# Feed-forward weights of an attention and spiking-FFN layer: cast by the DMA instead of by GpSimd

## What was changed

Each of the 64 weight pieces is loaded by one DMA that GpSimd issues, with an f32 source in HBM and the bf16 place in `AB1` or `AB2` as its destination. The staging slots, the casts and the semaphore `wcast` are gone. GpSimd starts when row tile 1 has landed (`x1`). It lets up to 12 to 16 pieces of W_fc be on their way: before every fourth piece it waits for the four that were issued 12 to 9 pieces before. TensorE waits for the pieces themselves. Sync loads row tiles 4 and 5 when W_fc pieces 20 to 23 have landed, tiles 6 and 7 when the last four have.

```diff
-            for i in range(32):
-                if i >= 8:
-                    sp.wait_ge(sem["wcast"], i - 7)
-                sp.dma_start(STG1[i % 8], Wfc_d[i // 4, i % 4]).then_inc(sem[f"w{i % 8}"], 16)
-                if i == 23:
-                    load_x(4)
-                    load_x(5)
-            load_x(6)
-            load_x(7)
-            for i in range(16):
-                sp.wait_ge(sem["wcast"], 32 + i - 7)
-                sp.dma_start(STG1[i % 8], Wpr_d[i]).then_inc(sem[f"w{i % 8}"], 16)
...
+            for gt in range(4, 8):
+                sp.wait_ge(sem["fc5" if gt < 6 else "fc7"], 64)
+                load_x(gt)
...
             for i in range(32):
-                po.wait_ge(sem[f"w{i % 8}"], 16 * (i // 8 + 1))
-                po.tensor_copy(fc_dst(i), STG1[i % 8]).then_inc(sem["wcast"], 1)
...
+                if i == 12:
+                    for r in range(4):
+                        po.wait_ge(sem[f"fa{r}"], 16)
+                elif i > 12 and i % 4 == 0:
+                    po.wait_ge(sem[f"fc{i // 4 - 3}"], 64)
+                po.dma_start(fc_dst(i), Wfc_d[i // 4, i % 4]).then_inc(sem[f"fa{i}" if i < 4 else f"fc{i // 4}"], 16)
+            for j in range(NJ):
+                if j % 4 == 0:
+                    po.wait_ge(sem[f"fc{5 + j // 4}" if j < 12 else f"pr{j - 9}"], 64 if j < 12 else 16)
+                po.dma_start(pr_dst(j), Wpr_d[j]).then_inc(sem[f"pr{j}"], 16)
...
             def first_hmm(j):
-                pe.wait_ge(sem["wcast"], 4 * (j // 4) + 4)
+                if j % 4 == 0:
+                    pe.wait_ge(sem[f"fc{j // 4}"], 64)
...
             def first_ymm(j, tiles):
-                pe.wait_ge(sem["wcast"], 32 + j + 1)
+                pe.wait_ge(sem[f"pr{j}"], 16)
```

More of the change, by code:

```diff
@@ L35 @@
 DIRECT = 26
[L36 to L48, removed]
 NC = NG - NJ
@@ L95 @@
 SILU_AT = {final_slot(2 * t) - (2 if t < 28 else 3): t for t in range(30)}
-DMA_SEMS = (["li", "lc"] + [f"x{i}" for i in range(8)] + [f"w{i}" for i in range(NSTG)] + [f"v{i}" for i in range(3)]
+DMA_SEMS = (["li", "lc"] + [f"x{i}" for i in range(8)] + [f"fa{i}" for i in range(4)] + [f"fc{q}" for q in range(1, 8)] + [f"pr{j}" for j in range(NJ)]
             + ["lw0", "lw1", "lw2", "lwk", "lq", "le", "lk0", "lk1", "lwt", "lf0", "lf1", "st_f0", "st_f1", "st_f2", "st_f3", "st_t0", "st_t1", "st_t2", "st_t3", "st_xn", "st_xt"]
@@ L100 @@
             + ["st_cnt0", "st_cnt1", "xf0", "xf1", "cr0", "cr1", "lx0", "lx1", "so0", "so1", "sot"])
-ENG_SEMS = ["wcast", "bias", "bn", "rstd", "norm", "tr", "trev", "trev_d", "xcp", "wqc", "qsc", "qsev", "ksc", "ksev", "pool",
+ENG_SEMS = ["bias", "bn", "rstd", "norm", "tr", "trev", "trev_d", "xcp", "wqc", "qsc", "qsev", "ksc", "ksev", "pool",
             "hmm", "relu", "sqr", "ymm", "y0", "yev_a", "yev_d", "spk", "pkw", "mmu", "mev", "cbm", "cbev", "pet", "dvt", "act",
@@ L214, in build_nc @@
                XSB[:, 0:1024], XSB[:, 1024:2048]]
-        STG1 = [AB2F[:, 8192 + i * 1024:8192 + (i + 1) * 1024] for i in range(8)]
-        STG2 = STG1 + [YS[:, 0:1024], YS[:, 1024:2048], RBH[:]]
         STGQ = [HRF[:, 6144:7168], HRF[:, 7168:8192], XS[:]]
@@ L434, in out_store @@
                 po.dma_start(out_d[t * 128:(t + 1) * 128, :], x_slot(t)).then_inc(sem[f"so{t % 2}"], 16)
+            po.wait_ge(sem["x1"], 16)
             for i in range(32):
-                po.wait_ge(sem[f"w{i % 8}"], 16 * (i // 8 + 1))
-                po.tensor_copy(fc_dst(i), STG1[i % 8]).then_inc(sem["wcast"], 1)
[L439 to L446, removed]
+                if i == 12:
[8 more added lines that the diff above has]
+                po.dma_start(pr_dst(j), Wpr_d[j]).then_inc(sem[f"pr{j}"], 16)
             for g in range(G0, NG):
@@ L509, in first_group @@
                 for r in range(4):
-                    pe.wait_ge(sem["wcast"], r + 1)
+                    pe.wait_ge(sem[f"fa{r}"], 16)
                     if r == 0:
```

## The program it belongs to

```python
x = hidden                                   # (8, 4096, 1024) f32
xn = layernorm(x)                            # (x - mean) / sqrt(var + 1e-5)
# attention part, 16 heads of 64
mixed_q, mixed_k = xn @ Wq + bq, xn @ Wk + bk
q_w = softmax((mixed_q @ Wqa + bqa) / 8, axis=seq)
pooled_q = sum over seq of q_w * mixed_q     # per head
mixed_qk = mixed_k * pooled_q
k_w = softmax((mixed_qk @ Wka + bka) / 8, axis=seq)
pooled_k = sum over seq of k_w * mixed_qk
s = (pooled_k * mixed_q) @ Wt + bt + mixed_q
# feed-forward part, 4096 hidden values
h = relu(xn @ W_fc.T) ** 2
y = h @ W_proj.T
mem = 0; n = 0
for _ in range(5):                           # spiking steps
    mem = 0.9 * mem + y - (mem > 1); n += (mem > 1)
out = x + s * silu(n / 5)
```

## Where the time went without the edit

| what | value |
|---|---|
| time, median of 3 (lowest, highest) | 1149.62 us (1147.42, 1151.53) |
| time of the profiled execution | 1150.07 us |
| its span, slowest core (all cores) | 1148.5 us (1142.2 to 1148.5) |
| granted TensorE clock, by core | 0.996 to 0.999 |
| TensorE busy | 1102.4 us, 96% |
| VectorE busy | 644.6 us, 56% |
| ScalarE busy | 301.1 us, 26% |
| GpSimd busy | 128.5 us, 11%, most of it before 130 us |
| chain that ended last | 93% TensorE, 3% VectorE, 2% issue, 1% DMA |
| the 32 casts of W_fc on GpSimd | 37.1 us, mean 1165 ns |
| W_fc, 32 loads of 512 KB | 11.5 us from issue to landing (median) |
| DMA queues by packets' bytes | Sync and others 124.31 MB, GpSimd's own queue 26.74 MB |

### Profiler output for the unedited kernel

How to read it: one execution, slowest core, us unless ns; L and a number is a source line. 1 busy time by engine, 2 the same in 40 slices (tenths; PEclk the granted TensorE clock), 3 DMA queues, 4 the chain that set the end, 5 groups by cost and what they waited for, 6 DMA issues and landing times.

```text
span 1148.5 us, 23997 instructions; the slowest of 8 cores (1142.2 to 1148.5 us)
## 1 busy us (share of the span) xinstructions
PE 1102.4 (96%) x8198; PEld 709.1 (62%) x8338; DVE 644.6 (56%) x1123; ACT 301.1 (26%) x713; POOL 128.5 (11%) x149
## 2 busy tenths in 40 slices
PE   3998999999999999999999999999999999999997
PEld 1443466677677677666767766777655555655663
DVE  4672077686767343654444375432475776875744
ACT  2330022434343321212121212223322222222221
POOL 2666230121000000000000000000010000000000
PEclk9998999999999999999999999999999999999999
DMA  8998651674433344103525301210355555554211
GB/s 258 324 338 281 228 210 64 228 232 174 171 143 140 102 135 160 47 11 103 174 81 162 127 11 51 97 47 1 102 211 184 193 202 186 193 181 166 74 56 56
DMA packets 53064, 169.55 MB, mean 148 GB/s; under 512 B 6338, under 2 KB 6466, under 8 KB 52434
## 3 DMA queue, kind: packets, MB, share of 16 engines
q1 hardware_dynamic: 40352, 124.31, 33.1%
q0 software_dynamic: 7552, 26.74, 6.1%
q10 hardware_dynamic: 5042, 16.96, 3.7%
HBM read 127.61 MB, written 40.37 MB: 146 GB/s over the span
## 4 chain that ended last, share of the span: by engine, by line
PE 93%; DVE 3%; issue 2%; DMA 1%; ACT 0%; DVEq 0%; SPq 0%; ACTq 0%
PE PS L558 33%; PE PS L570 33%; PE PS L708 9%; PE PS L538 5%; PE PS L525 3%; PE PS L679 2%; PE PS L496 1%; PE PS L597 1%; PE PS L645 1%; DVE SMF L988 1%; PE PS L664 1%; PE PS L516 1%; DMA X<-x 1%; DVE HR L1175 0%; PE PS L722 0%
## 5 line engine op out<-in xcount | busy, mean ns | idle before, releaser
L558 PE MATMUL PS<-XNF,AB 128*128 128x256 bf16 x3584 | 464.0, 273 | 0.0
L570 PE MATMUL PS<-AB,RBH 128*128 128x512 bf16 x1688 | 438.9, 379 | 6.7 <-issue 0.6
L558 PEld LDWEIGHTS PS<-XNF,AB 128*128 128x128 bf16 x3584 | 350.6, 98 | 134.3
L1201 DVE TENSOR_TENSOR RBH<-RBH 128x256 bf16<-128x256 f32 x448 | 194.5, 435 | 349.3 <-ACT RBH L946 347.0
L946 ACT ACTIVATE RBH<-PS 128x256 f32<-128x256 f32 x448 | 171.7, 384 | 664.9 <-PE PS L558 657.8
L570 PEld LDWEIGHTS PS<-AB,RBH 128*128 128x128 bf16 x1792 | 161.5, 97 | 135.4 <-issue 10.5
L1056 DVE SCALAR_TENSOR_TENSOR CNT<-YS,CNT 128x1024 bf16<-128x1024 f32 x104 | 127.4, 1225 | 0.0
L708 PE MATMUL PS<-HR 128*128 128x512 bf16 x482 | 114.7, 379 | 1.6
L708 PEld LDWEIGHTS PS<-HR 128*128 128x128 bf16 x512 | 49.9, 98 | 47.6 <-issue 0.5
L430 POOL DMA_DIRECT2D cnt_scratch<-CNT x22 | 11.9, 542 | 495.2 <-DVE CNT L1056 495.2
L538 PE MATMUL PS<-AB,HR 128*128 128x512 bf16 x250 | 57.4, 389 | 2.4 <-ACT X L827 1.1
(11 more groups left out here) (140 smaller groups left out, 654.7 us busy)
## 6 DMA issues: line engine op xcount, KB each, us to landing
X<-x SPq DMA_DIRECT2D x60, 512.0 KB, 4.3
AB<-Wfc SPq DMA_DIRECT2D x32, 512.0 KB, 11.5
out<-X POOLq DMA_DIRECT2D x30, 512.0 KB, 3.3
AB<-Wproj SPq DMA_DIRECT2D x26, 512.0 KB, 11.0
HR<-xn_scratch SPq DMA_DIRECT2D x16, 512.0 KB, 5.4
xtm_scratch<-XT ACTq DMA_DIRECT2D x13, 512.0 KB, 3.8
cnt_scratch<-CNT POOLq DMA_DIRECT2D x26, 256.0 KB, 3.2
HR<-cnt_scratch SPq DMA_DIRECT2D x26, 256.0 KB, 4.5
```

Source lines behind the costliest of these rows:

```text
L558: ins = pe.matmul(PS[4 + j % 2][:, 0:256], fc_cols(j, c), xnf(b)[:, c * 256:(c + 1) * 256], start=(c == 0), stop=(c == 7))
L570: ins = pe.matmul(PS[2 * t + nh][:], h2[:, t * 128:(t + 1) * 128], AB2[:, j * 1024 + nh * 512:j * 1024 + (nh + 1) * 512], start=(j == 0), ...
L1201: ve.tensor_mul(h2_slot(g), rr, rr).then_inc(sem["sqr"], 1)
```

## Expected

TensorE was taken as the bound, except where it waits for VectorE before 149 us. Savings of 3 us idle time, 1 us low clock and 1 to 2 us at the start sum to 5 to 6 us: 1144 us, range 1138 to 1175.

## Timing with the edit

Run time stayed within half a per cent, up by 0.16%.

The changed kernel takes 1151.08 us (median of 20 runs) and the kernel before 1148.79 us beside it. In some executions one die runs at a lower granted clock; ratios and means here leave those out. The ratio is 1.0016, with a 95% interval of 1.0008 to 1.0023: slower by about 1.8 us, where 5 to 6 us less had been forecast. By the mean over the eight cores, which depends less on the slowest one, the changed kernel's span is 1146.8 us (17 runs) and that of the kernel before 1144.9 us (16 runs, taken beside the experiments): 1.9 us more.

The account below looks back on a forecast made before the run.

Parts of the forecast that it names:

- From 149 us on nothing of the change acts there: From 149 us on the kernel was said to run at TensorE's own pace, untouched by the change.
- The sum: Whole kernel: less idle time and low clock between 67 and 95 us, plus an earlier start, 5 to 6 us less.
- 3 us of idle time and 1 us of clock from squares and norms without casts beside them: Between 67 and 95 us, VectorE's squares and norms nearer their shortest times without GpSimd's casts, saving TensorE these amounts.
- The idle term: Between 67 and 95 us, shorter squares and norms on VectorE were to save 3 us of TensorE's idle time.
- The clock term: Near the end of 70 to 100 us, low granted clock (mean 0.66) put at 2 us, one to be saved.
- The first loads 2 us sooner, 1 to 2 us of it to TensorE: At the start, weights held back until tile 1 is there; its load about 2 us sooner, 1 to 2 reaching TensorE.
- A casting DMA faster than 245 GB/s of source: Weight loads from about 10 to 147 us need 245 GB/s of source; a rate above that held somewhat likelier than not.
- The rival: Weight loads: casting DMA at 170 GB/s, kernel about 1205 us; at 230, 1155 us. Slower by over 0.3%: chance 0.34.

## Afterwards

### Why the prediction was wrong

**The main cause.** The changed kernel is 0.16% slower because GpSimd's closing drain grew by 3.9 us, more than the first stage gained. GpSimd issues 128 DMAs instead of 64, and its drain at the end of the program takes longer with more of them. It ended 5.32 us after GpSimd's last addition before and 9.23 us after it in the changed kernel, while Sync had seen the last store land and was done 5 us before the end. Three variants show that the DMAs do it. With 64 more DMAs of 128 bytes added to the kernel before, the drain ended after 10.55 us. With the changed kernel's weights in 19 DMAs instead of 64, same bytes and casts, it ended after 6.38 us. With 56 of the changed kernel's stores moved from GpSimd to Sync it ended after 5.97 us, and the kernel took 1149.26 us, no slower than before (ratio 0.9999, 0.9990 to 1.0008). 31 unused semaphores added to the kernel before left the drain at 5.32 us.

**"From 149 us on nothing of the change acts there": the step that failed.** It holds for the steady part, which takes 994 us in both kernels. It fails behind the last store, where the changed kernel spent 3.9 us more. The sum had no term for what the change does to the end of the program, though the change itself, DMAs issued by GpSimd, is what matters there. The kernel before showed where to look: its GpSimd drain of 7.6 us ended 1 us after Sync's, so it already set the end, and anything that lengthened it went into the time in full. What nothing in that one trace showed is that it grows with the number of DMAs. Of the some 7 us between the forecast of 5 to 6 us less and the measured 1.8 us more, the drain makes 3.9 and the clearing of 31 more semaphores 0.7; the rest are gains that were put too large.

**3 us of idle time and 1 us of clock from squares and norms without casts beside them: right in mechanism, too large.** The squares' mean on the slowest core fell from 1058 to 690 ns. With 44 casts put back in fours on GpSimd in the changed kernel, single squares took 5.3 us and the kernel 1176.6 us, so the casts are the cause. The Trainium skill bears on this in "SBUF — State Buffer", section "Who interferes with whom": a VectorE instruction with two SBUF inputs contends with a GpSimd instruction that reads SBUF, and the ports they share are an exclusive lock. The squares take both inputs from SBUF, and the trace agrees that they block: 0.69 us alone, up to 5.3 us beside four casts of 1.0 us each.

The idle term was read from the slowest core. There TensorE was idle for 2.8 us among the hidden chunks; by the median of the cores it was 0.7 us, and none is left after. In the stretch from the last hidden chunk to the steady part the idle time fell only from 4.7 to 3.9 us. That part is a chain of its own: statistics, norms and transposes of tiles 6 and 7 stand behind the last square, with or without casts.

The clock term came to little, though its price was about right. Behind that idle stretch the granted clock fell to its lower level, 1.2 GHz, on five of the eight cores in both kernels (mean from 85 to 100 us: 0.77 on two of them and 0.89 on three before, 0.77 on one and 0.89 on four after) and stayed full on the other three. In the changed kernel the three took 118.3 to 118.7 us from the first weights' matmul to the steady part, the five 120.5 to 122.0 us: by the medians the fall goes with 2.4 us. By the medians of all cores this part took 121.9 us before and 120.6 after, 1.3 us less where 4 were forecast.

**The first loads 2 us sooner, 1 to 2 us of it to TensorE: wrong.** Tile 1 took 7.2 us from its issue before and 6.6 us after (medians of the cores). Even these 0.6 us are no more than the spread between executions: with weight loads beside it tile 1 took 6.8 us in two others, and without them 6.5 to 7.1 us in three others. The clearing of 31 more semaphores, 6 more on TensorE's sequencer, put that issue 0.73 us later. Tile 1 landed at 11.5 and 11.7 us, the first weights' matmul began at 23.2 and 23.4 us. The weight loads were not what tile 1 waited for.

**A casting DMA faster than 245 GB/s of source: right.** Where almost only weights moved, casting DMAs wrote 167 GB/s of bf16, about 335 of source. The last piece landed at 125.2 us against 131.5 before (medians of the cores). The rival, a casting DMA so slow that the kernel takes 1155 to 1205 us, did not come about. The kernel did come out slower, to which the prediction gave a chance of 0.34, but not in this way.

**A price that the prediction left out.** Tiles 6 and 7 are now issued when the last W_fc piece has landed and share the engines with queued weights. By the median of the cores tile 7 landed at 82.7 us instead of 73.3, 2 us ahead of its statistics, on one core only 0.4 us ahead; no core of the profiled execution waited for it. With the weights in 19 DMAs it made VectorE wait on five cores, with the stores issued by Sync on three, for up to 1.9 us.

**What is left open.** In the mean over the cores the changed kernel takes 1.9 us more than before. With 3.9 us from the drain, some 2.0 us were gained ahead of it, more than the 1.3 of the profiled executions. With the stores issued by Sync the mean is 0.1 us above the kernel before and the drain 0.65 us longer, so only about 0.5 us were gained, though nothing in that kernel's first stage was changed. Tile 7's late landing accounts for some of the difference; the rest was not explained.

The account of the profiled executions, by medians of the cores: +0.7 us of semaphore clears, -2.0 us between them and the steady part, nothing in the steady part, +3.8 us behind the last landing; +2.5 us in all, where the times of the slowest core say about 1.8 us.

### What to carry to other kernels

Before moving DMAs to GpSimd, look at the last microseconds of the profile: if GpSimd's drain ends the program, each DMA that it issues cost 0.06 to 0.08 us there in these runs, hundreds of microseconds after it had landed and even when it moved 128 bytes. Fewer and larger DMAs or another issuing engine shorten the drain; whether the kernel gains is for the time to say, since 19 larger DMAs lost at the start what they gained at the end. Take a gain that comes from waits as the median over the cores, not from the slowest one. When loads are put in a new order, compare each landing with the moment of its use: a load that lands 2 us early in one execution is late in another.

### What the runs showed of the hardware

- GpSimd's closing drain took 7.6 us with 64 DMAs issued, 8.2 with 72, 8.6 with 83, 11.5 with 128, and 12.8 with 128 of which 64 moved 128 bytes each. It was the same on every core within 0.02 us. That it grows with the number of DMAs and not with the bytes is shown; why the 128-byte ones lengthened it more, 0.08 us each instead of 0.06, and what it does for each is not.
- VectorE's square got no turn between four GpSimd casts that stood back to back: it lasted up to 5.3 us, until all four were over, not one of 1.0 us.
- DMAs that cast f32 to bf16 moved about 335 GB/s of source, where plain f32 loads moved 336 to 345, and cost GpSimd about 0.55 us each to issue.
- 31 unused semaphores put the first load 0.73 us later, as the six more clears on TensorE's sequencer did, some 0.12 us apart.
